# An expert tile loop of 39 equal tiles, run as 32 whole tiles and seven of half width

## The chip, the cores and the metric

The kernel runs on one core of a Trainium2 chip (trn2). The metric is the device time of one execution in microseconds, the median of repeated executions; lower is better. An execution that was profiled gives the trace.

## What is computed

The input `x` has 128 x 64 = 8192 tokens of 128 features, in fp32. Four residual blocks follow one another: a graph layer with LSTM windows, a mixture of 32 small experts with one expert per token, a spectral graph layer, and a mixture of eight experts with two experts per token. The change is in the last one:

```python
gate_logits = xf @ Wg + bg                       # 8192 tokens, E = 8
top_w, top_i = jax.lax.top_k(gate_logits, 2)
top_w = jax.nn.softmax(top_w, axis=-1)
w_dense = jnp.sum(jax.nn.one_hot(top_i, E) * top_w[..., None], axis=1)
for e in range(E):
    h = jax.nn.gelu(xf @ W1[e] + b1[e], approximate=False)       # 128 -> 512
    out = out + w_dense[:, e:e + 1] * (h @ W2[e] + b2[e])        # 512 -> 128
x = x + out
```

## The kernel before

The first three blocks run in order with the tokens in `X` in SBUF. While the third block runs, the last one is prepared group by group: VectorE finds each token's two experts and its row (`choices`, `places`), and GpSimd scatters each token's normalised row with its number, its choice and the gap of its two logits into the DRAM array `slots` (L535, 128 indirect DMAs). `slots` has 8192 rows for each expert, prefilled with rows that belong to no token. Every token goes to two experts, so 16384 rows are to be computed, in an order that only the data decides.

When all rows are counted, `tables` (L1255 to L1276, VectorE) makes from the eight counts a table `TAB` of 39 columns: for tile k the expert, and the first row in `slots`. A tile is 512 rows (`TILE`) of one expert. 39 tiles (`TILES1`) are enough for any split of the rows over the experts: 32 if all tiles were full, and one part-filled tile more for seven experts. The program always runs 39 tiles, whatever the counts are.

The work of one tile k, with the hidden size of 512 in four chunks (`C1`), runs over all engines:

- SP (`load_weights`, `load_side`, `load_rows`) reads the tile's expert and row from `TAB` and issues four loads: 512 KB of first weights into `W1T`, 512 KB of second weights into `W2T` (two buffers each), the biases `BT`, and 264 KB of token rows `XR`. The first weights of tile k may be issued when the first products of tile k-2 are done, the second weights when the second products of tile k-2 are done, and the rows when `shares` of tile k-3 is done.
- TensorE turns the rows (`turn_tile`, four transposes), and computes for each chunk the first product into `PS` and, three chunks later (`LAG`), the second product. A `product` (L1824) is three fp32r matmuls of 128 x 512, a high and a low part of each operand without the low-low term. Two tiles later `turn_back` turns the result (four transposes).
- ScalarE copies the high part (`high_part`, L1512), makes the Gelu of each chunk twice (L1523, L1524), and a Tanh of four columns.
- VectorE makes the low parts (L1313, L1352), the weights and target rows (`shares`, L1322 to L1325), adds the bias (`biased`, L1342) and applies the weights (`weighted`, L1335).
- GpSimd writes 128 result rows with each of four indirect DMAs into `shares_out` (L542).

TensorE's order is written out by chunks, with the waits that matter here:

```python
if c == 0:
    pe.wait_ge(S["f1", "xl"], k + 1)
    pe.wait_ge(S["f1", f"w1{k % 2}"], 16 * (k // 2 + 1))
```

After the last tile SP loads the two shares of each token, VectorE adds them to `X`, and SP stores the output.

Of the kernel before, what the change touches and what calls it, by code (L numbers as in the profile page):

```python
# [13 lines left out]
F32 = mybir.dt.float32  # L14
# [7 lines left out]
P = 128  # L22
# [6 lines left out]
RING = 4  # L29
# [55 lines left out]
def build(nc, xT, xrows, adj, adjT, wg, bg0, bg1, wihT, whhT, bih, bhh, rwT, rb, f0w1, f0b1, f0w2, f0b2,  # L85
          g1w, g1b1, g1b2, wgate, bgate, f1w1, f1w2, f1b, out):
    with ExitStack() as ctx:
# [33 lines left out]
        INSIDE = sb("INSIDE", [P, 2, TILES1, E1 + 1])  # L121
        SLOT = sb("SLOT", [P, GROUPS1, LISTS], mybir.dt.uint32)
        MEAN1, VAR1 = sb("MEAN1", [P, G1 * 4]), sb("VAR1", [P, G1 * 4])
        COUNT = sb("COUNT", [P, 4, E1 + 1])
        OVER = sb("OVER", [P, E1, 16])
        PAST = sb("PAST", [P, TILES1, E1 + 2])
        TABF = (EQ1[:, :, :].rearrange("p b e -> p (b e)")[:, 0:2 * TILES1].rearrange("p (a k) -> p a k", a=2))
        TAB = sb("TAB", [P, 2, TILES1], I32)
        WSIDE = sb("WSIDE", [P, 3, 4, 4])
        SEND = sb("SEND", [P, SENDS, 4], mybir.dt.uint32)  # L130
        PADDING = sb("PADDING", [P, 1920])
# [20 lines left out]
        iota_k1 = sb("iota_k1", [P, TILES1])  # L152
# [164 lines left out]

        GATES = (0, 2, 1, 3)
# [14 lines left out]
        def _(sp):  # L333
# [101 lines left out]
            sp.wait_ge(S["f1", "added0"], 16 * 4 * ((TILES1 + 1) // 2))  # L435
            sp.wait_ge(S["f1", "added1"], 16 * 4 * (TILES1 // 2))
# [12 lines left out]
        def _(pool):  # L449
# [19 lines left out]
            g.iota(iota_k1[:, :], [[1, TILES1]], base=0, channel_multiplier=0, allow_small_or_imprecise_dtypes=True)  # L469
# [52 lines left out]
            g.memset(PAST[:, :, E1 + 1:E1 + 2], 0.0)  # L522
            g.memset(COUNT[:, 1, 0:1], 0.0)
# [23 lines left out]
        def _(dve):  # L547
# [707 lines left out]
            def tables():  # L1255
                many, start, base, kind = (COUNT[:, n, :] for n in range(4))
                small(v.scalar_tensor_tensor(many[:, 0:E1], iota_9[:, 0:E1], -float(CAP), FIRST[:, :, LISTS], ALU.mult, ALU.add))
                small(v.tensor_tensor(OVER[:, :, :], many[:, 0:E1].unsqueeze(2).to_broadcast([P, E1, 16]),
                                      iota_j[:, :].unsqueeze(1).to_broadcast([P, E1, 16]), ALU.is_gt))
                small(v.tensor_reduce(many[:, 0:E1], OVER[:, :, :], AX.X, ALU.add))  # L1260
                small(v.tensor_tensor_scan(start[:, 1:E1 + 1], ones[:, 0:E1], many[:, 0:E1], 0.0, ALU.mult, ALU.add))
                v.tensor_scalar(kind, iota_9[:, :], float(E1 - 1), None, ALU.min)
                small(v.tensor_scalar(base, iota_9[:, :], float(CAP), None, ALU.mult))
                small(v.scalar_tensor_tensor(base, start, -float(TILE), base, ALU.mult, ALU.add))

                def per_tile(x):
                    return x.unsqueeze(1).to_broadcast([P, TILES1, E1 + 1])

                small(v.tensor_tensor(PAST[:, :, 0:E1 + 1], iota_k1[:, :].unsqueeze(2).to_broadcast([P, TILES1, E1 + 1]),
                                      per_tile(start), ALU.is_ge))  # L1270
                small(v.tensor_tensor(PAST[:, :, 0:E1 + 1], PAST[:, :, 0:E1 + 1], PAST[:, :, 1:E1 + 2], ALU.subtract))
                v.tensor_tensor(INSIDE[:, 0, :, :], PAST[:, :, 0:E1 + 1], per_tile(base), ALU.mult)
# [38 lines left out]
            def low_part(k):  # L1311
                dve.wait_ge(S["f1", "xh"], k + 1)
                v.tensor_tensor(XL[:, k % 2, :], PS[:, 0, :], XH[:, k % 2, :].bitcast(F32), ALU.subtract)\  # L1313
                 .then_inc(S["f1", "xl"], 1)

            def shares(k):
                is_first, gap, weight, place = (WSIDE[:, k % 3, n, :] for n in range(4))
                dve.wait_ge(S["f1", f"xr{k % 3}"], 16 * (k // 3 + 1))
                dve.wait_ge(S["f1", f"bt{k % 4}"], 16 * (k // 4 + 1))
                if k >= SENDS:  # L1320
                    dve.wait_ge(S["f1", f"added{k % 2}"], 16 * 4 * ((k - SENDS) // 2 + 1))
                small(v.tensor_scalar(is_first, XR[:, k % 3, :, CHOICE], BT[:, k % 4, 5:6], 0.5, ALU.is_equal, ALU.subtract))  # L1322
                v.tensor_tensor(gap, is_first, XR[:, k % 3, :, GAP], ALU.mult).then_inc(S["f1", "gs"], 1)
                small(v.scalar_tensor_tensor(place, is_first, -float(TOK), XR[:, k % 3, :, TOKEN], ALU.mult, ALU.add))
                v.scalar_tensor_tensor(SEND[:, k % SENDS, :], place, TOK / 2.0, spare_id[:, k % 2, :], ALU.add, ALU.min)\  # L1325
                 .then_inc(S["f1", "idx"], 1)

            def weighted(k):
                weight = WSIDE[:, k % 3, 2, :]
                dve.wait_ge(S["f1", "tanh"], k + 1)  # L1330
                small(v.tensor_scalar(weight, weight, 0.5, 0.5, ALU.mult, ALU.add))
                dve.wait_ge(S["f1", "back"], k + 1)
                if k >= 2:
                    dve.wait_ge(S["f1", f"added{k % 2}"], 16 * 4 * (k // 2))
                v.tensor_tensor(blocks(BACK[:, k % 2, :]), blocks(PS[:, 6 + k % 2, :]),  # L1335
                                weight.unsqueeze(2).to_broadcast([P, 4, P]), ALU.mult).then_inc(S["f1", "out"], 1)

            def biased(k):
                dve.wait_ge(S["f1", "used"], C1 * (k + 1))
                if k >= 2:  # L1340
                    dve.wait_ge(S["f1", "back"], k - 1)
                v.tensor_scalar(YF[:, k % 2, :], PS[:, 4 + k % 2, :], BT[:, k % 4, 4:5], None, ALU.add)\  # L1342
                 .then_inc(S["f1", "yf"], 1)

            low_part(0)
            for j in range(C1 * TILES1 + 6):
                k, c = j // C1, j % C1
                if k < TILES1:
# [3 lines left out]
                    v.tensor_tensor(HIDL[:, j % RING, :], NX[:, j % RING, :], HIDH[:, j % RING, :].bitcast(F32), ALU.subtract)\  # L1352
# [19 lines left out]
        def _(act):  # L1372
# [135 lines left out]
            def high_part(k):  # L1508
                act.wait_ge(S["f1", "xT"], k + 1)
                if k >= 2:  # L1510
                    act.wait_ge(S["f1", "hid"], C1 * (k - 1))
                a(XH[:, k % 2, :], PS[:, 0, :], ACT.Copy).then_inc(S["f1", "xh"], 1)  # L1512
# [3 lines left out]
            for j in range(C1 * TILES1):  # L1516
# [6 lines left out]
                a(HIDH[:, j % RING, :], PS[:, 1 + j % 3, :], ACT.Gelu, bias=BT[:, k % 4, c:c + 1])  # L1523
                a(NX[:, j % RING, :], PS[:, 1 + j % 3, :], ACT.Gelu, bias=BT[:, k % 4, c:c + 1]).then_inc(S["f1", "act"], 1)  # L1524
                if c == 0 and k + 1 < TILES1:
                    high_part(k + 1)
                if c == 1:
                    act.wait_ge(S["f1", "gs"], k + 1)
                    a(WSIDE[:, k % 3, 2, :], WSIDE[:, k % 3, 1, :], ACT.Tanh).then_inc(S["f1", "tanh"], 1)
# [3 lines left out]
        def _(pe):  # L1533
# [224 lines left out]
            def turned(out, src):  # L1758
                for q in range(4):
# [69 lines left out]
            def turn_tile(k):  # L1829
                pe.wait_ge(S["f1", f"xr{k % 3}"], 16 * (k // 3 + 1))  # L1830
                turned(PS[:, 0, :], XR[:, k % 3, :, :]).then_inc(S["f1", "xT"], 1)

            def turn_back(k):
# [3 lines left out]
                turned(PS[:, 6 + k % 2, :], YF[:, k % 2, :].rearrange("p (q d) -> p q d", q=4)).then_inc(S["f1", "back"], 1)  # L1837

            turn_tile(0)
            for j in range(C1 * TILES1 + 6):  # L1840
                k, c = j // C1, j % C1
                if k < TILES1:
# [6 lines left out]
                    product(PS[:, 1 + j % 3, :], W1T[:, k % 2, 0, cols], W1T[:, k % 2, 1, cols], XH[:, k % 2, :], XL[:, k % 2, :],  # L1849
# [4 lines left out]
                if 0 <= i < C1 * TILES1:  # L1854
                    k, c = i // C1, i % C1
                    cols = slice(c * P, (c + 1) * P)
                    if c == 0:
                        pe.wait_ge(S["f1", f"w2{k % 2}"], 16 * (k // 2 + 1))
                        if k >= 2:
                            pe.wait_ge(S["f1", "yf"], k - 1)  # L1860
                    pe.wait_ge(S["f1", "low"], i + 1)
                    product(PS[:, 4 + k % 2, :], W2T[:, k % 2, 0, cols], W2T[:, k % 2, 1, cols],
                            HIDH[:, i % RING, :], HIDL[:, i % RING, :], c == 0, c == C1 - 1).then_inc(S["f1", "used"], 1)
# [41 lines left out]
```

## Time and profile before

| | us |
|---|---|
| median of 3 runs | 1587.33 (1586.61 to 1589.1) |
| the profiled execution, its own time | 1588.17 |
| its span, first to last instruction | 1586.4 |
| last block's tile loop, first product to end of TensorE | about 1281 to 1538 |

The mean granted TensorE clock over the span is 0.861. The profile gives for each engine its busy time and what ended its idle time; the chain of waits follows the end of the kernel back to its start. Rows of its views stand below.

### The profile page before, as it was taken

Reading aid. Unit: us, or ns where it says so; the run is one execution under the profiler, and the core shown is the slowest. Engines: PE = TensorE matmul, PEld = TensorE weight load, DVE = VectorE, ACT = ScalarE, POOL = GpSimd, SP = SyncE. Lnnn points to the kernel's source line nnn. Section 1 sums busy time; section 2 is a strip of 40 time slices with the busy share of each in tenths; the row PEclk is TensorE's granted clock in tenths of the full one; section 3 lists DMA queues with packets and bytes.
Section 4 is the critical chain, followed back from the end, with each engine's and each line's share of the span. In section 5 each row is a group of like instructions: output and inputs, shape, how many; then the busy total and the mean of one; then the engine's idle time right before and its main releaser. Section 6 shows DMA issues by size and latency. Waiting matters only on the chain.

```text
span 1586.4 us, 20899 instructions
## 1 busy us (share of the span) xinstructions
PE 1286.2 (81%) x4822; PEld 802.8 (51%) x4822; DVE 1210.5 (76%) x6213; ACT 679.5 (43%) x1364; POOL 377.8 (24%) x401
## 2 busy tenths in 40 slices
PE   4767766888787878798999999998887179999970
PEld 3656653333454333576333333337776158878860
DVE  7888887988988789546999997855666248888864
ACT  2333324754454433222333333324334068888860
POOL 1000000000000011304400000000777626666660
PEclk8555556999999988888999999998888579999995
DMA  9339920000000000001300000000111257777749
GB/s 346 103 129 337 334 90 0 0 0 1 0 0 0 1 1 0 1 0 69 145 1 0 1 0 0 1 2 6 54 54 53 87 153 248 248 238 246 246 153 322
DMA packets 82506, 145.54 MB, mean 92 GB/s; under 512 B 17408, under 2 KB 57504, under 8 KB 81376
## 3 DMA queue, kind: packets, MB, share of 16 engines
q1 hardware_dynamic: 73312, 125.53, 24.4%
q0 software_dynamic: 9088, 18.89, 3.4%
q8 instruction: 30, 0.49, 0.1%
q14 instruction: 76, 0.62, 0.1%
HBM read 76.34 MB, written 67.99 MB: 91 GB/s over the span
## 4 chain that ended last, share of the span: by engine, by line
PE 60%; DVE 24%; POOL 5%; ACT 4%; issue 4%; DMA 2%; SPq 1%; ACTq 0%; POOLq 0%; DVEq 0%
PE PS L1732 8%; PE PS L1722 7%; PE PS L1669 6%; PE PS L1662 5%; PE PS L1825 4%; PE PS L1827 4%; PE PS L1826 4%; POOL slots L535 4%; PE PS L1724 3%; PE PS L1760 2%; PE PS L1605 2%; PE PS L1770 2%; PE PS L1701 1%; ACT SQ L1429 1%; PE PS L1546 1%
## 5 line engine op out<-in xcount | busy, mean ns | idle before, releaser
L1662 PE MATMUL PS<-Hh,WL 128*128 x504 | 213.3, 573 | 40.3 <-ACT CX L1429 20.6
L542 POOL DMA_INDIRECT shares_out<-NXT,SEND x156 | 159.7, 1024 | 116.2 <-DVE NXT L1335 78.3
L497 POOL TENSOR_TENSOR X<-X,Hh 128x512 f32<-128x512 f32 x16 | 26.1, 1665 | 631.6 <-DVE Hh L1003 631.6
L1662 PEld LDWEIGHTS PS<-Hh,WL 128*128 128x128 f32 x504 | 100.1, 202 | 147.9 <-issue 134.2
L1466 ACT ACTIVATE CX<-PS,B 128x512 f32<-128x512 f32 x128 | 87.3, 686 | 189.0 <-PE PS L1724 188.9
L1669 PE MATMUL PS<-NX,WL 128*128 128x512 f32 (+1 forms) x288 | 123.7, 576 | 29.0 <-DVE NX L1003 29.0
L535 POOL DMA_INDIRECT slots<-XROW,SLOT x128 | 123.1, 962 | 89.3 <-DVE SLOT L1252 47.0
L1732 PE MATMUL PS<-CX,W 128*128 128x512 f32 x256 | 141.9, 641 | 0.0
L1352 DVE TENSOR_TENSOR HIDL<-NX,HIDH 128x512 fp32r<-128x512 f32 x156 | 108.9, 698 | 42.6 <-ACT NX L1524 38.8
L1722 PE MATMUL PS<-Hh,W 128*128 (+1 forms) x256 | 133.2, 602 | 1.2 <-ACT WL L1447 0.9
L1523 ACT ACTIVATE HIDH<-PS,BT 128x512 fp32r<-128x512 f32 x156 | 107.7, 690 | 35.3 <-PE PS L1827 24.0
L1429 ACT ACTIVATE CX<-PS,BLS 128x512 f32<-128x512 f32 (+1 forms) x126 | 76.5, 635 | 96.3 <-PE PS L1669 62.7
L1429 ACT ACTIVATE SQ<-PS,BLS 128x512 f32<-128x512 f32 (+1 forms) x126 | 76.8, 640 | 69.1 <-PE PS L1669 60.1
L1524 ACT ACTIVATE NX<-PS,BT 128x512 f32<-128x512 f32 x156 | 106.3, 681 | 0.0
L1669 PEld LDWEIGHTS PS<-NX,WL 128*128 128x128 f32 x288 | 57.7, 204 | 90.8 <-issue 41.7
L1605 PE MATMUL PS<-QB,YQ 64*128 64x64 f32 (+42 forms) x128 | 38.8, 391 | 70.2 <-DVE QB L824 68.2
L1378 ACT ACTIVATE sc<-sc,eps_c 128x1 f32<-128x1 f32 (+1 forms) x63 | 18.6, 295 | 172.3 <-DVE sc L796 169.4
L518 POOL TENSOR_TENSOR X<-X,SQ 128x512 f32 x16 | 20.4, 1272 | 266.5 <-ACT SQ L1472 266.5
L1722 PEld LDWEIGHTS PS<-Hh,W 128*128 128x128 f32 x256 | 46.7, 190 | 63.8 <-issue 63.3
L1605 PEld LDWEIGHTS PS<-QB,YQ 64*128 64x128 f32 x128 | 30.3, 293 | 86.2 <-DVE QB L824 83.2
L1567 PE MATMUL PS<-MIX_A,SQ 128*128 128x128 f32 x256 | 63.7, 429 | 8.2 <-DVE SQ L584 7.6
L1825 PE MATMUL PS<-XH,W1T 128*128 128x512 f32 x156 | 65.9, 422 | 2.4 <-DVE XL L1313 1.4
(466 smaller groups left out, 3023.5 us busy)
## 6 DMA issues: line engine op xcount, KB each, us to landing
slots<-LG SPq DMA_DIRECT2D x30, 1188.0 KB, 15.1
W1T<-wsplit SPq DMA_DIRECT2D x39, 512.0 KB
W2T<-wsplit SPq DMA_DIRECT2D x39, 512.0 KB, 4.2
XR<-slots SPq DMA_DIRECT2D x39, 264.0 KB, 2.8
XROW<-shares_out SPq DMA_DIRECT2D x16, 512.0 KB, 7.8
X<-xT SPq DMA_DIRECT2D x4, 1024.0 KB, 10.3
W<-f1w SPq DMA_DIRECT2D x2, 2048.0 KB, 12.3
wsplit<-W1T SPq DMA_DIRECT2D x8, 512.0 KB, 2.7
```

The source lines that it names most:

```text
L535: g.indirect_dma_start(slots, bass.IndirectOffsetOnAxis(ap=SLOT[:, h, j:j + 1], axis=0), XROW[:, h * G1 + u, q, :], None).then_inc(S["f1", ...
L542: g.indirect_dma_start(shares_out, bass.IndirectOffsetOnAxis(ap=SEND[:, k % SENDS, q:q + 1], axis=0), BACK[:, k % 2, q * P:(q + 1) * P], N ...
L1352: v.tensor_tensor(HIDL[:, j % RING, :], NX[:, j % RING, :], HIDH[:, j % RING, :].bitcast(F32), ALU.subtract)\
L1429: last = a(GT[u][:, k, 0:cols], PS[:, 4 * u + k, 0:cols], ACT.Tanh if k == 2 else ACT.Sigmoid, bias=BLS[:, p - 1, k:k + 1])
L1523: a(HIDH[:, j % RING, :], PS[:, 1 + j % 3, :], ACT.Gelu, bias=BT[:, k % 4, c:c + 1])
L1524: a(NX[:, j % RING, :], PS[:, 1 + j % 3, :], ACT.Gelu, bias=BT[:, k % 4, c:c + 1]).then_inc(S["f1", "act"], 1)
L1605: mm(PS[:, 0, i:NODES], YQ[:, 0:1].broadcast_to([NODES, P]), QB[0:NODES, i:], start=True, stop=True)\
L1662: ins = mm(wide(PS[:, 4 * u + k, :], p), WIH[:, p - 1, k, :], window(p, i, u, t), start=True, stop=(t == 0))
L1669: mm(wide(PS[:, 4 * u + k, :], p), WHH[:, p - 1, k, :], wide(HS[:, u, :], p), start=False, stop=True).then_inc(L[p, "gate"], 1)
L1722: mm(PS[:, k % 4, :], W10[:, c, :], Hh[:, tok(g * GROUP + u)], start=True, stop=False)
L1732: mm(PS[:, 4 + u, :], W20[:, c, :], CX[:, j % 4, :], start=(c == 0), stop=False)\
L1825: mm(out, wh, xh, start=start, stop=False)
```

## The change

A tile is now either whole (512 rows) or half (`HALF_TILE`, 256 rows). 32 whole tiles and seven halves hold any split of the rows, and the loop still has 39 steps: `RUN` = 4 whole tiles, then a half, seven times over, and four whole tiles at the end. The half steps are k = 4, 9, 14, 19, 24, 29 and 34. `parts(k)` is 4 or 2 blocks of 128 rows; `wide_of(k)` is 512 or 256 columns. The same weights are loaded for a half as for a whole tile.

```diff
+HALF_TILE = TILE // 2
+FULLS = 2 * TOK // TILE
+HALVES = (2 * TOK + E1 * (HALF_TILE - 1)) // HALF_TILE - 2 * FULLS
+RUN = FULLS // (HALVES + 1)
+TILES1 = FULLS + HALVES
+PLACES = (HALVES + 1) * (RUN + 1)
...
+        def parts(k):
+            return (HALF_TILE if k % (RUN + 1) == RUN else TILE) // P
+
+        def wide_of(k):
+            return slice(0, parts(k) * P)
+
+        def sent_by(k):
+
+            return 16 * sum(parts(n) for n in range(k % 2, k + 1, 2))
...
-                sp.dma_start(XR[:, k % 3, :, :], slots[bass.ds(first, TILE), :].rearrange("(p q) c -> p q c", q=4))\
+                sp.dma_start(XR[:, k % 3, 0:parts(k), :],
+                             slots[bass.ds(first, parts(k) * P), :].rearrange("(p q) c -> p q c", q=parts(k)))\
...
-            g.memset(PAST[:, :, E1 + 1:E1 + 2], 0.0)
-            g.memset(COUNT[:, 1, 0:1], 0.0)
+            g.memset(PAST[:, :, :, E1 + 1:E1 + 2].rearrange("p a k e -> p (a k) e"), 0.0)
+            g.memset(COUNT[:, :, :], 0.0)
...
-                for q in range(4):
+                for q in range(parts(k)):
                     g.indirect_dma_start(shares_out, bass.IndirectOffsetOnAxis(ap=SEND[:, k % SENDS, q:q + 1], axis=0),
...
-                v.tensor_tensor(XL[:, k % 2, :], PS[:, 0, :], XH[:, k % 2, :].bitcast(F32), ALU.subtract)\
+                w = wide_of(k)
+                v.tensor_tensor(XL[:, k % 2, w], PS[:, 0, w], XH[:, k % 2, w].bitcast(F32), ALU.subtract)\
...
-                a(HIDH[:, j % RING, :], PS[:, 1 + j % 3, :], ACT.Gelu, bias=BT[:, k % 4, c:c + 1])
+                w = wide_of(k)
+                a(HIDH[:, j % RING, w], PS[:, 1 + j % 3, w], ACT.Gelu, bias=BT[:, k % 4, c:c + 1])
...
-                    product(PS[:, 1 + j % 3, :], W1T[:, k % 2, 0, cols], W1T[:, k % 2, 1, cols], XH[:, k % 2, :], XL[:, k % 2, :],
+                    w = wide_of(k)
+                    product(PS[:, 1 + j % 3, w], W1T[:, k % 2, 0, cols], W1T[:, k % 2, 1, cols], XH[:, k % 2, w], XL[:, k % 2, w],
                             True, True).then_inc(S["f1", "hid"], 1)
```

The same narrowing is applied in `shares`, `weighted`, `biased`, `high_part`, the second product and both turns, and the waits on `added0` and `added1` count two or four DMAs by `sent_by`. `tables` counts whole tiles and halves for each expert and places both kinds: an expert's rest of more than 256 rows takes a whole tile, a smaller one a half; whole tiles beyond 32 use pairs of half steps, and with fewer whole tiles the spare whole steps hold halves. A few of its new lines:

```diff
+                small(v.tensor_scalar(many[:, 0:E1], many[:, 0:E1], float(HALF_TILE), None, ALU.subtract))
...
+                v.tensor_scalar(in_runs(chosen)[:, :, 0:RUN], tile_in_turn[:, :, 0:RUN], total, None, ALU.is_lt)
...
+                small(v.tensor_tensor(whole[:, :, 0:E1 + 1], whole[:, :, 0:E1 + 1], per_place(base_whole), ALU.mult))
```

Three small constants (`tile_in_turn`, `tile_whole`, `tile_row`) replace `iota_k1` in GpSimd's start, and the unused `PADDING` shrinks.

TensorE around the end of the first half, from its last chunk's first product on, before (the names are the output, the moving or stationary operands and the moving columns; L1760 are the transposes):

```order
L1825 MATMUL PS<-XH,W1T 128x512
L1826 MATMUL PS<-XH,W1T 128x512
L1827 MATMUL PS<-XL,W1T 128x512
L1825 MATMUL PS<-HIDH,W2T 128x512
L1826 MATMUL PS<-HIDH,W2T 128x512
L1827 MATMUL PS<-HIDL,W2T 128x512
L1825 MATMUL PS<-XH,W1T 128x512
L1826 MATMUL PS<-XH,W1T 128x512
L1827 MATMUL PS<-XL,W1T 128x512
L1760 MATMUL PS<-ident,XR 128x128 x4
```

and the same ten rows now:

```order
L1892 MATMUL PS<-XH,W1T 128x256
L1893 MATMUL PS<-XH,W1T 128x256
L1894 MATMUL PS<-XL,W1T 128x256
L1892 MATMUL PS<-HIDH,W2T 128x256
L1893 MATMUL PS<-HIDH,W2T 128x256
L1894 MATMUL PS<-HIDL,W2T 128x256
L1892 MATMUL PS<-XH,W1T 128x512
L1893 MATMUL PS<-XH,W1T 128x512
L1894 MATMUL PS<-XL,W1T 128x512
L1827 MATMUL PS<-ident,XR 128x128 x4
```

Number and order of the matmuls are the same; 24 of each half step's are narrower, and because the second products run three chunks later they lie partly among the first products of the next tile.

SP where it loads a half's token rows, now; before, that size is 128x528 at every step and the rest reads the same:

```order
L401 TENSOR_LOAD TAB [waits f1_hid]
L401 ISA x2
L402 ISA
L402 DMA W1T<-wsplit 128x1024
L407 TENSOR_LOAD TAB [waits f1_idx,f1_yf]
L407 ISA x2
L408 ISA
L408 DMA BT<-bsplit 128x8
L420 TENSOR_LOAD TAB [waits f1_idx,f1_xT]
L420 ISA x2
L421 ISA
L421 DMA XR<-slots 128x264
```

Nothing moved in the queue: one load of rows is half as long, no weight load is gone.

## Rows read from the trace of the kernel before

**Rows 1.** The page: busy time of each engine, share of the span, instructions
```profile
PE 1286.2 (81%) x4822; PEld 802.8 (51%) x4822; DVE 1210.5 (76%) x6213; ACT 679.5 (43%) x1364; POOL 377.8 (24%) x401
```
**Rows 2.** Windows: length, busy us of PE, PEld, DVE, ACT, POOL; clock, DMA share, GB/s
```profile
1350.00:1400.00 50.00, 50.00 (x250) 40.86 (x249) 42.76 (x92) 43.79 (x77) 31.54 (x31) 1.00 0.79 243
1400.00:1450.00 50.00, 49.05 (x241) 39.72 (x240) 40.33 (x93) 42.48 (x76) 31.67 (x31) 1.00 0.77 240
1552.00:1586.00 34.00, 0.00 (x0) 0.00 (x0) 19.59 (x16) 0.00 (x0) 0.00 (x0) 0.50 1.03 368
```
**Rows 3.** Chain of waits, in order of time: start, length, what
```profile
1398.04 0.44 PE PS L1760 x4
...
1404.52 0.44 PE PS L1760 x4
```
**Rows 4.** Timeline of TensorE: start, length, line, tiles, shape, count
```profile
1403.65 0.39 PE L1825 MATMUL PS<-XH,W1T 128*128 128x512 f32 x1
1403.89 0.39 PE L1826 MATMUL PS<-XH,W1T 128*128 128x512 f32 x1
...
1135.97 1.85 PE L1812 MATMUL PS<-WGATE,NXT 128*128 128x8 f32 x16
```
**Rows 5.** Single lines of TensorE: duration ns min/median/max, first and last start
```profile
L1825 PEld LDWEIGHTS PS<-XH,W1T x156: 186/188/337, 1280.9 to 1532.7; 128*128 128x128 f32 x156
L1812 PEld LDWEIGHTS PS<-WGATE,NXT x128: 192/192/333, 1094.4 to 1235.8; 128*128 128x128 f32 x128
```
**Rows 6.** Groups in 1280 to 1540: busy us, mean ns, idle before and its releaser
```profile
L1352 DVE TENSOR_TENSOR HIDL<-NX,HIDH 128x512 fp32r<-128x512 f32 x156 | 108.9, 698 | 42.6 <-ACT NX L1524 38.8
L1523 ACT ACTIVATE HIDH<-PS,BT 128x512 fp32r<-128x512 f32 x156 | 107.7, 690 | 35.3 <-PE PS L1827 24.0
L1529 ACT ACTIVATE WSIDE<-WSIDE 128x4 f32<-128x4 f32 x39 | 7.9, 204 | 0.0
L1323 DVE TENSOR_TENSOR WSIDE<-WSIDE,XR 128x4 f32<-128x4 f32 x39 | 6.5, 167 | 1.3
```
**Rows 7.** Timeline of SP's queue: issues of one tile
```profile
1404.28 0.34 SPq L385 DMA_DIRECT2D W1T<-wsplit  x1
1405.44 0.34 SPq L391 DMA_DIRECT2D BT<-bsplit  x1
```
**Rows 8.** DMA view, 1280 to 1540: KB each, median us to landing; and BT's own range
```profile
W2T<-wsplit SPq DMA_DIRECT2D x38, 512.0 KB, 4.2
...
DMA to landing us min/median/max: 3.7/4.0/4.6
```
**Rows 9.** Timeline of the weight load and first matmul after it
```profile
1411.22 0.19 PEld L1825 LDWEIGHTS PS<-XH,W1T 128*128 128x128 f32 x1 [1.36 <-issue]
1411.25 0.47 PE L1825 MATMUL PS<-XH,W1T 128*128 128x512 f32 x1 [0.95 <-issue]
```
**Rows 10.** Waits of the weight loads in 1280 to 1540: total us, times, longest
```profile
PEld PS L1825 <- issue: 1.8, 3, 1.4
```
**Rows 11.** Timeline of VectorE in the table, of GpSimd's last scatter, of SP's loads
```profile
1242.52 0.17 DVE L1257 SCALAR_TENSOR_TENSOR COUNT<-iota,FIRST 128x8 f32<-128x8 f32 x1
1244.10 0.53 DVE L1269 TENSOR_TENSOR PAST<-iota_k,COUNT 128x351 f32<-128x351 f32 x1
1246.21 0.88 DVE L1274 TENSOR_REDUCE EQ<-INSIDE 128x78 f32<-128x702 f32 x1
1247.36 0.20 DVE L1276 CAST TAB<-EQ 128x78 int32<-128x78 f32 x1
...
1252.05 0.34 SPq L385 DMA_DIRECT2D W1T<-wsplit  x1
...
1272.58 0.96 POOL L535 DMA_INDIRECT slots<-XROW,SLOT  x1 [0.30 <-issue]
```
**Rows 12.** Timeline of GpSimd before the third block, and who waits for it
```profile
1060.60 0.20 POOL L522 MEMSET PAST<- 128x39 f32 x1
...
1060.69 0.21 POOL L524 MEMSET KEEPS<- 128x136 f32 x1
```

More of the change, by code:

```diff
@@ L468, in _ @@
             g.memset(PAD[:, :, TOKEN:TOKEN + 1], NO_TOKEN)
-            g.iota(iota_k1[:, :], [[1, TILES1]], base=0, channel_multiplier=0, allow_small_or_imprecise_dtypes=True)
+            for numbers, step, first, apart in ((tile_in_turn, 1, 0, [[1, HALVES + 1]]),
+                                                (tile_whole, 1, FULLS, [[1, (HALVES + 1) // 2], [0, 2]]),
+                                                (tile_row, TILE, FULLS * TILE, [[HALF_TILE, HALVES + 1]])):
+                g.iota(numbers[:, :, 0:RUN], [[step * RUN, HALVES + 1], [step, RUN]], base=0, channel_multiplier=0,
+                       allow_small_or_imprecise_dtypes=True)
+                g.iota(numbers[:, :, RUN], apart, base=first, channel_multiplier=0, allow_small_or_imprecise_dtypes=True)
             g.iota(iota_j[:, :], [[TILE, 16]], base=0, channel_multiplier=0, allow_small_or_imprecise_dtypes=True)
@@ L1255, in tables, with in_runs @@
             def tables():
-                many, start, base, kind = (COUNT[:, n, :] for n in range(4))
+                many, wholes, halves, first_whole, first_half, base_whole, base_half, kind = (COUNT[:, n, :] for n in range(8))
+                extra, short, ahead, lead = (BOUND[:, n:n + 1] for n in range(4))
+                whole, half = PAST[:, 0, :, :], PAST[:, 1, :, :]
+                chosen, in_turn, rows_in = (INDEX[:, n, :] for n in range(3))
+                def in_runs(x):
+                    return x.rearrange("p (a b) -> p a b", b=RUN + 1)
@@ L1266, in per_tile @@
[L1266 to L1272, printed above, removed]
@@ new lines, in tables @@
+                small(v.tensor_scalar(in_runs(in_turn)[:, :, RUN], tile_in_turn[:, :, RUN], lead, None, ALU.subtract))
+                v.tensor_tensor(in_runs(rows_in), in_runs(chosen), tile_row[:, :, :], ALU.mult)
+                v.tensor_tensor(whole[:, :, 0:E1 + 1], per_expert(tile_whole[:, :, :].rearrange("p a b -> p (a b)"), E1 + 1),
+                                per_place(first_whole), ALU.is_ge)
+                small(v.tensor_tensor(half[:, :, 0:E1 + 1], per_expert(in_turn, E1 + 1), per_place(first_half), ALU.is_ge))
@@ new lines, in tables @@
+                v.tensor_tensor(INSIDE[:, 0, :, :], whole[:, :, 0:E1 + 1], whole[:, :, 1:E1 + 2], ALU.subtract)
+                small(v.tensor_tensor(INSIDE[:, 1, :, :], half[:, :, 0:E1 + 1], half[:, :, 1:E1 + 2], ALU.subtract))
+                small(v.tensor_tensor(whole[:, :, 0:E1 + 1], INSIDE[:, 0, :, :], per_expert(chosen, E1 + 1), ALU.mult))
+                small(v.tensor_scalar(chosen, chosen, -1.0, 1.0, ALU.mult, ALU.add))
+                small(v.tensor_tensor(half[:, :, 0:E1 + 1], INSIDE[:, 1, :, :], per_expert(chosen, E1 + 1), ALU.mult))
@@ L1320, in shares @@
                 if k >= SENDS:
[L1321 to L1325, printed above, removed]
+                    dve.wait_ge(S["f1", f"added{k % 2}"], sent_by(k - SENDS))
+                small(v.tensor_scalar(is_first, XR[:, k % 3, q, CHOICE], BT[:, k % 4, 5:6], 0.5, ALU.is_equal, ALU.subtract))
+                v.tensor_tensor(gap, is_first, XR[:, k % 3, q, GAP], ALU.mult).then_inc(S["f1", "gs"], 1)
+                small(v.scalar_tensor_tensor(place, is_first, -float(TOK), XR[:, k % 3, q, TOKEN], ALU.mult, ALU.add))
+                v.scalar_tensor_tensor(SEND[:, k % SENDS, q], place, TOK / 2.0, spare_id[:, k % 2, q], ALU.add, ALU.min)\
                  .then_inc(S["f1", "idx"], 1)
             def weighted(k):
-                weight = WSIDE[:, k % 3, 2, :]
+                w, n = wide_of(k), parts(k)
+                weight = WSIDE[:, k % 3, 2, 0:n]
                 dve.wait_ge(S["f1", "tanh"], k + 1)
@@ L1756, in _, with turned @@
             pe.wait_ge(mixes_ready, 1)
-            def turned(out, src):
-                for q in range(4):
+            def turned(out, src, n=4):
+                for q in range(n):
                     last = nc.tensor.transpose(out[:, q * P:(q + 1) * P], src[:, q, 0:D], ident[:, :])
```

91 lines of the change are left out of this document (59 added, 32 removed).

## Prediction

> **What bounds the kernel now.** The page first: TensorE is busy 81% of the span, VectorE 76% [rows 1], an average over four blocks that says nothing yet on the changed loop. So next the windows inside that loop: in both 50 us windows TensorE is busy 49.05 to 50.00 of 50 us at a clock of 1.00, which is 2.4 GHz, with VectorE at 40 to 43, ScalarE at 42 to 44, GpSimd at 32 and the DMA engines at 0.77 to 0.79 [rows 2]. TensorE bounds the loop. The chain of waits agrees and gives the period: inside the loop it consists of TensorE alone, and the transposes that open one tile and the next stand at 1398.04 and 1404.52 [rows 3], 6.48 us apart. The timeline explains these 6.48 us: successive matmuls of 512 columns start 0.24 us apart (1403.65, 1403.89) [rows 4]; with 24 of them and two groups of four transposes of 0.44 us each [rows 3], (6.48 - 0.88)/24 = 0.233 us is one matmul. 39 x 6.48 = 253 us is the loop.
>
> Close behind stands something that the busy shares hide: the first weights of the next tile. SP issues W1T at 1404.28 and BT 1.16 us later [rows 7]; BT lands 4.0 us after its issue (3.7 to 4.6) [rows 8], in the same queue behind W1T, so I put W1T's landing at 1.16 + 4.0 = 5.16 us after its issue. It is needed when the next tile's first matmul is due, at 1403.65 + 6.48 = 1410.13, which is 5.85 us after the issue. The margin is 0.7 us. Once it was used up: that very load was late, and the weight load of the next tile stands at 1411.22 after an idle time whose releaser is given only as issue [rows 9]. Of all 39 tiles, three weight loads idled so, 1.8 us in all [rows 10].
>
> **The change, part by part.**
>
> *Matmuls.* In seven steps 24 matmuls have 256 moving columns in place of 512, and four transposes go. The trace has no fp32r matmul of 256 columns. From above: 0.233, the price at 512. From below: the 16 matmuls with 8 columns take 1.85 us together [rows 4], about 0.111 apart with the end of the last taken off, though their weight load is listed with 192 ns [rows 5]; and four transposes of 128 columns take 0.44, or 0.11 each [rows 3]. So about 0.11 is the floor under a 128 x 128 weight load, and 512 columns at 2.4 GHz are 0.213 with 0.020 on top. 256 columns then are 0.107 + 0.020 = 0.127, over the floor. A straight line from (128, 0.11) to (512, 0.233) gives 0.151 as the dear end; the cheap end is 0.111. I take 0.127, since 20 ns fits the only long matmul there is. Saved in a half: 24 x (0.233 - 0.127) + 0.44 = 2.99 us; 2.4 with the dear end, 3.4 with the cheap one.
>
> The Trainium skill ("TensorE: Matmul & The Clock Gate", Back-to-back issue gap) gives a sustained spacing of about 81 ns for 128 columns and 131 ns for 512, a flat line on which 256 columns cost about 98. The trace does not agree: it has 110 and 233. By the page a half would save an estimated 24 x 0.033 + 0.44, about 1.2 us.
>
> *The first weights.* No weight load is removed, and the loads keep their places in SP's queue; what shrinks is the time in which they must land. Between the issue of W1T for the tile behind a half and its first matmul lie 15 of the narrow matmuls: 12 of the half's four first products and 3 of its one second product that comes before. 15 x 0.106 = 1.6 us: 5.85 becomes 4.25, against a landing of 5.16, so TensorE waits 0.9 us. For the tile after that, again 15 narrow ones lie in between (the last 3 first products' matmuls, 12 of second products), but the 0.9 of the first wait comes on top: 5.16 against 5.16, no wait at the median. Delays do not average out against early landings, and a late weight load also makes the restart rougher (0.47 us for the first matmul, not 0.39 [rows 9, 4]), so I add 0.2. **1.1 us for each half.** Ends: none, if W1T lands as W2T does, in 4.2 us [rows 8]; or 1.16 + 4.6 - 4.25 = 1.5 plus the same 0.2, with BT's worst landing.
>
> The second weights W2T have the same 4.25 or more plus that wait, about 5.3, against 4.2 [rows 8]: no wait.
>
> The Trainium skill ("DMA: Bandwidth & Descriptors", Anatomy of one DMA) has a fixed 2.0 us plus bytes at 436 GB/s. For the two weight loads together, 1 MB, that is an estimated 4.4 us from W2T's issue, 3.3 from W1T's, and no wait at all. The trace shows 4.2 for W2T alone.
>
> *ScalarE and VectorE.* An ACTIVATE of 512 columns takes 690 ns and one of 4 columns 204; on VectorE 698 and 167 [rows 6]. 256 fewer columns save 0.24 and 0.27. A whole tile keeps ScalarE busy 43.79/50 x 6.48 = 5.7 us and VectorE 42.76/50 x 6.48 = 5.5 [rows 2]; with nine and seven instructions narrowed a half has 3.5 and 3.7. TensorE's half is 6.48 - 2.99 = 3.49 and with the wait 4.6, so both stay hidden. If the wait were gone, VectorE would be next, 0.2 us later. GpSimd has two DMA issues fewer of its four; it idles already.
>
> *The DMA engines.* 243 GB/s x 6.48 = 1.57 MB for a whole tile [rows 2]; a half drops 0.13 MB of rows and 0.13 of results: 1.31 MB. At the 368 GB/s of the last stage [rows 2] that is 3.6 us, under 4.6. So bandwidth is not the limit, time to landing is.
>
> *The table.* VectorE's 14 instructions from 1242.52 to 1247.56 become 38. 11 have 360 columns, priced by the 0.53 of 351 columns, one reduction 0.88 [rows 11], four at most 0.3, 22 about 0.2, with 0.04 between them: some 14 us, ending near 1256. SP's four loads behind it end their issue at 1252.39 before, so about 1261 now, and land by 1267. The scatter's last issue is at 1272.58 [rows 11], and no tile can start before that has landed. Cost nothing; the cover is 1272.6 - 1256 = 16 us for the table and some 6 for the loads, and beyond it the cost would be one to one.
>
> *Clears.* PAST grows from 39 to 80 elements and COUNT from 1 to 72, ahead of the signal that starts the third block. 0.20 for 39 strided elements, 0.21 for 136 [rows 12]: at most 0.1 us. The added constants at the start run while GpSimd has nothing else: nothing.
>
> **Sum.** 7 x (2.99 - 1.1) - 0.1 = 13.1 us. 1588.17 - 13.1 = 1575.1 for the profiled execution, which stood 0.84 above the median of the runs. For the median: **1574.2 us.**
>
> **Rivals.**
>
> *The loads keep up.* Then 7 x (2.99 - 0.2) = 19.5, with VectorE's 0.2: 1567.7. For it: W2T's 4.2, and only three gaps in 39 tiles [rows 10]. Against: BT's landing behind W1T, never under 3.7, which puts W1T at 4.9 or a little less. The skill's fixed-plus-bytes rule above would lead here. 0.15.
>
> *The narrow matmul is bound by its weight load.* The fp32r weight load is listed with 188 ns [rows 5]. If it paced the half, 24 x (0.233 - 0.188) + 0.44 = 1.5 saved, the window would shrink by 15 x 0.045 = 0.7 to 5.15, and the wait stay near 0.1: 7 x 1.4 = 9.9, 1577.3. Against: the 192 ns loads that run 0.111 apart [rows 4, 5]. The flat line of the skill's spacing would give about as much, 7 x 1.2 = 8.4. 0.15.
>
> *Late weights cost more than the half gives.* At step 4 and every fifth from there, the wait for W1T of the tile behind decides; it turns the sign when it passes 2.99 us, a landing over 4.25 + 2.99 = 7.2 us. The one late load landed 1411.22 - 1404.28 = 6.9 us after its issue [rows 7, 9]. If bunching made 8 us the rule, the wait would be 3.75 + 0.2, and 7 x 0.96 = 6.7 lost: 1594. Against: the bytes of a half fit easily, and 36 of 39 tiles follow without such a gap [rows 10]. 0.03.
>
> *The narrower steps are not there.* TensorE's order shows 256 columns in seven steps of an unconditional loop, so this has no chance of its own.
>
> A fall of TensorE's clock in the waits is no case either: the window from 1400 to 1450 holds the one late load and reads 1.00 [rows 2, 9].
>
> **How the numbers follow.** My forecast has 0.65, the three rivals 0.15, 0.15 and 0.03, and 0.02 is left for what I did not see. The cheap matmul without wait gives 7 x 3.4 = 24, 1563.5; the dear one with the long wait 7 x (2.4 - 1.7) = 4.9, 1582.4. Leaving a little out at both ends: 1565.5 to 1581. A measurement of this kernel tells from no change what exceeds 0.2%, 3.2 us. All but the slow rival lie beyond that: faster 0.94, within 0.2% 0.03, slower 0.03.
>
> **What would show it.** Right: matmuls of 256 columns about 0.127 apart; whole tiles still 6.48; the step behind a half with an idle time of about 1 us before its first weight load, released by a DMA or issue; the loop ended some 13 us earlier; the first tile's start unmoved at about 1281. Wrong: narrow matmuls 0.15 or more apart; no gap behind a half; a gap also before whole tiles far from one; TensorE waiting for VectorE's XL or bias; the first product moved later by the table.

## The result and the profile after

| | before | after |
|---|---|---|
| median | 1586.61 (1583.75 to 1589.1, 5 runs) | 1573.91 (1572.71 to 1577.3, 5 runs) |
| ratio | | 0.9923, 95% interval 0.9908 to 0.9937 |
| span of the profiled execution | 1586.4 | 1572.1 |

The change takes 12.7 us off. Forecast were 1574.2 us and 13.1 us less. Measured again later beside two other kernels (below), it took 9.2 us off (1585.61 to 1576.4): the ratio was 0.9949, interval 0.9929 to 0.9970. So the gain is 0.8% by the first comparison and 0.5% by the second; the two intervals share only 0.9929 to 0.9937.

The page after, its busy line, which answers to [rows 1]: the shares are within one point of those before.

```profile
PE 1266.0 (81%) x4794; PEld 788.3 (50%) x4794; DVE 1195.6 (76%) x6237; ACT 663.2 (42%) x1364; POOL 361.7 (23%) x392
```

The windows in the loop after, which answer to [rows 2] (length, busy us of PE, PEld, DVE, ACT and POOL, granted clock, DMA share, GB/s): TensorE is no longer busy all the time, though its granted clock stays at 1.00, and the DMA engines carry 250 and 256 GB/s where they carried 243 and 240.

```profile
1350.00:1400.00 50.00, 49.14 (x256) 40.56 (x255) 39.69 (x101) 42.78 (x83) 29.59 (x29) 1.00 0.78 250
1400.00:1450.00 50.00, 47.83 (x255) 39.42 (x254) 37.96 (x96) 42.01 (x82) 30.07 (x30) 1.00 0.80 256
```

What the idle time is shows in the timeline of TensorE, its weight loads and SP's queue at the half step 14 and the start of step 15 (start, length, line, tiles, shape; in brackets the idle time and what ended it). It answers to [rows 4, 7, 9].

```profile
1366.60 0.28 PE L1892 MATMUL PS<-XH,W1T 128*128 128x256 f32 x1
...
1366.71 0.28 PE L1893 MATMUL PS<-XH,W1T 128*128 128x256 f32 x1
...
1366.83 0.28 PE L1894 MATMUL PS<-XL,W1T 128*128 128x256 f32 x1
...
1367.24 0.34 SPq L402 DMA_DIRECT2D W1T<-wsplit  x1
...
1368.40 0.34 SPq L408 DMA_DIRECT2D BT<-bsplit  x1
...
1372.47 0.19 PEld L1892 LDWEIGHTS PS<-XH,W1T 128*128 128x128 f32 x1 [1.04 <-issue]
1372.50 0.47 PE L1892 MATMUL PS<-XH,W1T 128*128 128x512 f32 x1 [0.86 <-issue]
```

Three matmuls of 256 columns start within 0.23 us, about 0.117 apart. W1T of step 15 is issued at 1367.24, and its first weight load starts at 1372.47, 5.2 us later, after an idle time of 1.04 us. The same trace has a record of every DMA packet. The last 4096-byte packet of W1T ends at 1372.03, 0.44 us before that weight load starts. Behind all seven halves it is 0.39 to 0.45 us from W1T's last packet to the weight load, so these waits end with W1T's landing.

The waits of the weight loads over the loop, 1275 to 1530 (total us, times, longest), answer to [rows 10]. The wait of 37.2 us before the first tile, which ends with the first rows, and one of 0.2 are left out:

```profile
PEld PS L1892 <- issue: 7.7, 9, 1.2
PEld PS L1892 <- DVE XL L1374: 5.7, 8, 1.8
PEld PS L1827 <- DVE NXT L1407: 2.3, 4, 1.3
PEld PS L1892 <- DMA W2T<-wsplit: 1.0, 2, 0.6
```

The waits named issue, at the first matmul of a tile, rose from 1.8 us in three to 7.7 us in nine. Six of the nine stand behind the first six halves, 0.87 to 1.23 us each, and one of 0.17 behind the last, whose W1T was there 4.3 us after its issue. The other two, 0.25 and 0.91 us, stand before tiles 9 and 36. Of the eight waits for VectorE's XL two belong to the start of the loop; the other six stand before the second tile behind a half, 0.30 to 0.76 us. In three of those six XL had been ready for 0.17 to 0.71 us, so there the wait ended with the weights and not with XL.

The groups of both widths in the same stretch (busy us, mean ns of one, idle before), which answer to [rows 6]. Half the columns take 0.22 us off an ACTIVATE, and 0.27 off the VectorE instruction, whose mean at 512 columns is 687 ns here.

```profile
L1590 ACT ACTIVATE HIDH<-PS,BT 128x512 fp32r<-128x512 f32 x128 | 88.3, 690 | 31.7 <-PE PS L1894 25.2
...
L1590 ACT ACTIVATE HIDH<-PS,BT 128x256 fp32r<-128x256 f32 x28 | 13.3, 474 | 6.1 <-PE PS L1894 5.2
...
L1418 DVE TENSOR_TENSOR HIDL<-NX,HIDH 128x256 fp32r<-128x256 f32 x28 | 11.7, 418 | 5.2 <-ACT NX L1591 5.2
```

The table and its surroundings, timelines of VectorE, SP and GpSimd, which answer to [rows 11]: first and last instruction of the table, a wide one and the reduction, SP's last load behind it, the last scatter issue.

```profile
1242.65 0.17 DVE L1293 SCALAR_TENSOR_TENSOR COUNT<-iota,FIRST 128x8 f32<-128x8 f32 x1
...
1247.17 0.53 DVE L1321 TENSOR_TENSOR PAST<-tile_whole,COUNT 128x360 f32<-128x360 f32 x1
...
1253.13 0.90 DVE L1334 TENSOR_REDUCE EQ<-INSIDE 128x80 f32<-128x720 f32 x1
...
1254.30 0.35 DVE L1336 CAST TAB<-EQ 128x80 int32<-128x80 f32 x1
...
1259.04 0.34 SPq L402 DMA_DIRECT2D W1T<-wsplit  x1
...
1271.36 0.96 POOL L558 DMA_INDIRECT slots<-XROW,SLOT  x1 [0.31 <-issue]
```

The table now takes 12.0 us and ends 16.7 us before the last scatter is issued. The clears before the third block, and who waits for them, answer to [rows 12]; the last line is that of the kernel before:

```profile
1061.10 0.27 POOL L545 MEMSET PAST<- 128x80 f32 x1
1061.22 0.21 POOL L546 MEMSET COUNT<- 128x72 f32 x1
...
1061.83 3.78 PE L1852 MATMUL PS<-X,mean_w 128*128 128x512 f32 x4 [1.23 <-POOLq L549]
...
1061.18 3.78 PE L1785 MATMUL PS<-X,mean_w 128*128 128x512 f32 x4 [1.09 <-POOLq L526]
```

**Where the 14.3 us between the two spans are.** The first product starts at 1279.65, before at 1280.95: 1.3 us. In the thirteen profiled executions told of here it lies between 1278.2 and 1281.0, once at 1286.5, so this is variation in what goes before. From there to the last tile's first product it is 233.66 us, before 247.20: 13.5 us. What follows takes 58.8 us, before 58.3.

Step lengths are the surest measure of the loop. They are worked out from the timeline, as the time from one step's first product to the next one's, and averaged over the seven places. With halves, the step ahead of a half is 6.25, shorter by the half's two missing transposes, and so is the one two behind (+2) if nothing waits. In the kernel before, one of the seven places holds its one late load, a step of 7.60; without it that mean is 6.48. In four of the rows below, +2 holds one long step 36 (told of at the end), which adds 0.15 to 0.31 to that mean:

```
                              half   +1     +2     +3     first to last step
before (all whole)            6.64   6.49   6.48   6.48   247.20
after                         5.72   5.87   6.36   6.47   233.66
after, again                  5.86   5.75   6.41   6.50   234.26
products wide                 6.47   6.47   6.29   6.49   242.78
products 128 columns          5.49   5.98   6.36   6.48   232.74
half of W1T's bytes           4.98   6.17   6.57   6.49   232.05
third W1T buffer              4.79   5.85   6.42   6.47   227.32
third W1T and W2T buffer      4.76   5.62   6.69   6.46   227.24
the same, again               4.75   5.63   6.53   6.47   226.30
```

### The profile page after: what moved, and what is told of

The parts are those of the page before. It is cut to its first block, busy times and chain, and to the rows that moved or that the text cites. A ratio compares the mean times of both kernels' runs of the same rounds, so it can differ in the third digit from the quotient of the medians.

```text
span 1572.1 us, 20858 instructions
## 1 busy us (share of the span) xinstructions
PE 1266.0 (81%) x4794; PEld 788.3 (50%) x4794; DVE 1195.6 (76%) x6237; ACT 663.2 (42%) x1364; POOL 361.7 (23%) x392
## 4 chain that ended last, share of the span: by engine, by line
PE 60%; DVE 24%; POOL 5%; ACT 4%; issue 4%; DMA 2%; SPq 1%; ACTq 0%; POOLq 0%; DVEq 0%
PE PS L1799 8%; PE PS L1789 7%; PE PS L1736 6%; PE PS L1729 6%; PE PS L1892 4%; POOL slots L558 4%; PE PS L1893 4%; PE PS L1894 4%; PE PS L1791 3%; PE PS L1827 2%; PE PS L1672 2%; PE PS L1837 2%; PE PS L1768 1%; ACT SQ L1495 1%; PE PS L1613 1%
## 5 line engine op out<-in xcount | busy, mean ns | idle before, releaser
L565 POOL DMA_INDIRECT shares_out<-NXT,SEND x142 | 142.7, 1005 | 119.5 <-DVE NXT L1398 75.8
L1418 DVE TENSOR_TENSOR HIDL<-NX,HIDH 128x512 fp32r<-128x512 f32 (+1 forms) x156 | 98.9, 639 | 50.3 <-ACT NX L1591 50.1
L1590 ACT ACTIVATE HIDH<-PS,BT 128x512 fp32r<-128x512 f32 (+1 forms) x156 | 101.6, 651 | 37.8 <-PE PS L1894 30.4
L1591 ACT ACTIVATE NX<-PS,BT 128x512 f32<-128x512 f32 (+1 forms) x156 | 100.7, 645 | 0.0
L1892 PE MATMUL PS<-XH,W1T 128*128 128x512 f32 (+1 forms) x156 | 63.6, 408 | 8.4 <-issue 6.4
```

What stands on the lines that cost most here:

```text
L1418: v.tensor_tensor(HIDL[:, j % RING, w], NX[:, j % RING, w], HIDH[:, j % RING, w].bitcast(F32), ALU.subtract)\
L1590: a(HIDH[:, j % RING, w], PS[:, 1 + j % 3, w], ACT.Gelu, bias=BT[:, k % 4, c:c + 1])
L1591: a(NX[:, j % RING, w], PS[:, 1 + j % 3, w], ACT.Gelu, bias=BT[:, k % 4, c:c + 1]).then_inc(S["f1", "act"], 1)
L1892: mm(out, wh, xh, start=start, stop=False)
```

## The experiments

Each was compared with the kernel before on the same chip.

**A third buffer for the first weights.** A tensor W1C in place of most of PADDING, and each load one tile earlier at its place in SP's queue:

```diff
-        PADDING = sb("PADDING", [P, 1200])
+        W1C = sb("W1C", [P, 2, H1], F32R)
+        PADDING = sb("PADDING", [P, 176])
...
                     sp.wait_ge(S["f1", "hid"], C1 * (k - 1))
-                    load_weights(k, 0)
+                    if k + 1 < TILES1:
+                        load_weights(k + 1, 0)
```

> The change with a third buffer for the first weights (in the unused PADDING), so that each first-weight load is issued one tile earlier, at the same place of SP's queue. Landing theory (the wait behind a half is the time from issue to landing of W1T against a shortened window): the gaps of about 1 us before the first weight load behind each half and the small ones one tile later go, some 1.2 to 1.4 us for each of seven halves, and the time falls from 1573.9 to about 1565 (1563 to 1568). VectorE theory (XL or the bias of the tile behind the half comes late anyway): TensorE waits about as long, now for VectorE, 1571 to 1574. Bandwidth theory (the 16 engines cannot carry the weights of a half in its time): the wait only moves, 1571 to 1574.

Measured: 1571.0 us (1567.46 to 1572.31), ratio 0.9905 (0.9883 to 0.9927). The half step fell from 5.72 to 4.79 us, no wait named issue is left at a first product, and the loop is 6.3 us shorter. So the wait behind a half was the landing of W1T, which speaks against VectorE and against bandwidth at this place. But the median fell by about 3 us and not by 9. The profiled execution, 1567.46, is the fastest of its four; the other three took 1570.4 to 1572.3. The intervals of the two ratios overlap, so it is the steps that show the gain and not the medians. The step behind stayed at 5.85, because the second weights are now late, as the waits of the weight loads show:

```profile
PEld PS L1902 <- DMA W2T<-wsplit: 3.8, 7, 0.9
PEld PS L1902 <- DVE XL L1384: 3.3, 4, 1.8
```

**The table alone.** All steps 512 wide; half steps also compute 256 rows that belong to others.

```diff
         def parts(k):
-            return (HALF_TILE if k % (RUN + 1) == RUN else TILE) // P
+            return TILE // P
```

> The change with every step run 512 wide: the new table, the new constants and clears stay, no step is narrower. It leaves the narrowing out, so that half steps also compute 256 rows that belong to a neighbour or to nobody. If the table and the clears cost nothing, as predicted: the time of the kernel before, ratio 1.000 within 0.002, table 38 instructions of some 14 us and the first product not later. If the table were on the path: 8 us more than before, about 1595.

Measured: 1585.29 us, ratio 1.0001 (0.9986 to 1.0017), steps of 6.47, first product at 1279.56. The table and the clears cost nothing that can be measured.

**Wide products, the rest narrow.**

```diff
-                    w = wide_of(k)
+                    w = slice(0, TILE)
                     product(PS[:, 1 + j % 3, w], W1T[:, k % 2, 0, cols], W1T[:, k % 2, 1, cols], XH[:, k % 2, w], XL[:, k % 2, w],
```

(the second product alike)

> The change with all products 512 columns wide again, while ScalarE, VectorE, the rows, the transposes and the result DMAs of a half stay narrow; the second 256 columns are left over from an earlier tile and are used by nobody. TensorE theory: only the four transposes of each half are saved, 7 x 0.44 = 3 us, about 1583 to 1584, ratio about 0.998. If ScalarE or VectorE paced the half steps, the time would stay near 1574.

Measured: 1582.75 us, ratio 0.9969 (0.9954 to 0.9985). The five steps around a half take 31.98 us in place of 32.40, and the difference of 0.42 is that of the four transposes, 0.44. TensorE alone carries the gain; narrowing ScalarE and VectorE gives nothing by itself.

**The halves in a row.** The same table, the places run in another order, so 16 whole, seven halves, 16 whole:

```diff
+        ORDER = WHOLE_PLACES[:16] + HALF_PLACES + WHOLE_PLACES[16:]
...
-                e = sp.value_load(TAB[0:1, 1, k:k + 1], min_val=0, max_val=E1 - 1)
+                e = sp.value_load(TAB[0:1, 1, ORDER[k]:ORDER[k] + 1], min_val=0, max_val=E1 - 1)
```

> The change with the same table, but the 39 places run in another order: 16 whole, the seven halves in a row, 16 whole. Landing theory: with two weight buffers a load is issued when the tile before last has finished its first products, so between halves one period cannot be shorter than SP's 0.75 us, the landing of about 5.2 and minus a product, 5.4 to 5.9 us: seven halves save about 0.8 us each and 1 or 2 us more at the ends, 1578 to 1581. Bandwidth theory: a half carries 1.31 MB, at 368 GB/s 3.6 to 4.2 us a half, 1567 to 1571. If the place of the halves did not matter: 1574.

Measured: 1577.85 us, ratio 0.9948 (0.9931 to 0.9965). The seven halves last 5.36, 5.58, 5.61, 5.17, 6.56, 4.23 and 6.60 us. Their mean of 5.59 is the landing theory's period, far from the 3.6 to 4.2 of bandwidth; single steps are not, and the two longest hold waits of 2.3 and 1.9 us for the second weights, for which that theory had no term. Both weights are late there:

```profile
PEld PS L1896 <- DMA W2T<-wsplit: 6.0, 4, 2.3
...
PEld PS L1896 <- issue: 5.1, 5, 1.4
```

This is also the one trace in which the granted clock falls inside the loop, to 0.50 from 1397.3 to 1400.7. TensorE had just waited twice, 0.81 and 1.38 us; a wait of 2.31 us some seven us later brought no such fall (window, busy times as above, granted clock, DMA share, GB/s):

```profile
1395.00:1400.00 5.00, 3.21 (x15) 3.04 (x16) 2.54 (x10) 2.10 (x6) 3.29 (x4) 0.73 0.89 291
```

The step that holds it, the fourth, takes 5.17 us, less than its neighbours, so the mean does not rest on it; what it cost in all was not measured.

**Three buffers for both weights.** A tensor W2C laid over a table of the eigenvalue part that is dead by then, and the second-weight loads one tile earlier too.

```diff
-                if k >= 1:
-                    load_weights(k, 1)
+                if 1 <= k < TILES1 - 1:
+                    load_weights(k + 1, 1)
```

> The change with a third buffer for both the first and the second weights, each load issued one tile earlier at its old place in SP's queue. Landing theory: the waits that came back in the run with a third first-weight buffer (second weights landing late, 3.8 us over seven tiles) go as well, so that five tiles take 29.1 to 29.4 us (TensorE's own work) and the time falls 1 to 3 us below that run, about 1568. Bandwidth theory: the waits only move again, 1571. VectorE theory: small waits for XL or the bias take their place, under 0.3 us a half, 1569.

Measured: 1567.59 us, ratio 0.9881 (0.9860 to 0.9902). The step behind a half is 5.62, and no wait for either weight is left. VectorE's waits of 0.31 to 0.65 us for XL stand there instead, so the landing theory and the VectorE theory each hold in part. The intervals of this ratio and of that with one third buffer overlap, and the two loops are equally long in the traces; without step 36, this one is 1.3 us shorter. In this trace one whole step near the end, 36, takes 8.53 us; see below.

**The kernel before with a third buffer for the first weights**, the same edit.

> The kernel before, with the third buffer for the first weights. Landing theory: whole tiles have a margin of about 0.7 us, so nothing is to be had, ratio 1.000 (the one late load of about 1 us may go). If the buffer itself gained something apart from the halves: 0.997 or less.

Measured: 1588.32 us, ratio 0.9997 (0.9982 to 1.0012); every step from the third on is 6.48 or 6.49, and the one late load is gone. A whole tile needs no earlier load.

**Products of 128 columns in the half steps.** The other 128 of a half's 256 columns are left over from earlier tiles.

```diff
-                    w = wide_of(k)
+                    w = slice(0, TILE if parts(k) == 4 else P)
```

> The change with the products of a half step 128 columns wide in place of 256, all else as in the change; three quarters of a tile's columns are left over from earlier tiles. It measures what sets the spacing of narrow matmuls. If the weight load is the floor: spacing stays at 0.11 to 0.117 us, as for 256 columns, and the time at about 1573. If the moving columns set it: spacing 0.06 to 0.08, with the freed time lost again in longer waits for W1T.

Measured: one run, 1572.7 us. The timeline of TensorE in a half step:

```profile
1368.02 0.27 PE L1893 MATMUL PS<-XH,W1T 128*128 128x128 f32 x1
1368.13 0.28 PE L1894 MATMUL PS<-XL,W1T 128*128 128x128 f32 x1
```

They start 0.11 us apart, against 0.117 with twice the columns, so a narrower tile would give TensorE almost nothing more. That this floor is the weight load's, and not a fixed price of a matmul, is shown in the trace of the kernel before: the first two of the 16 matmuls with 8 columns start 0.031 us apart (1135.968 and 1135.999), while the weight loads keep to 0.111 and 0.112 us (1135.859, 1135.970, 1136.082), and the other matmuls follow at the pace of the loads. At 256 columns the matmul has all but reached that floor.

**Half of W1T's bytes for the tile behind a half.** Its low parts are left over from two tiles before.

```diff
+                a = 1 if w == 0 and k and parts(k - 1) == 2 else 2
-                sp.dma_start((W1T, W2T)[w][:, k % 2, :, :].bitcast(F32),
+                sp.dma_start((W1T, W2T)[w][:, k % 2, 0:a, :].bitcast(F32),
```

> The change, but the first-weight load of the tile behind each half brings only the high parts, 256 KB in place of 512; the low parts are left over from two tiles before. If bytes in the queue set the landing: W1T lands some 0.8 us earlier (256 KB at 315 GB/s), the wait behind a half falls from about 1.0 to 0.2 us, and the time to about 1568. If a fixed time sets it: the wait stays at 1 us and the time at 1574.

Measured: 1572.24 us (1569.25 to 1574.66), ratio 0.9904 (0.9879 to 0.9929). The half step fell by 0.73 us, to 4.98: bytes in the queue are part of the landing, as expected of them. The time did not fall to 1568, since the next step rose from 5.87 to 6.17. The W1T of the second tile behind a half is issued 6.1 us after the half's start in both traces, whether TensorE waits longer or shorter in between, so the wait behind the half had also given this load time to land.

**The change and the three buffers once more, on one chip.**

> The changed kernel as it is, for a comparison on one chip with the next two. 0.992 of the kernel before, about 1574.

Measured: 1576.4 us (1572.98 to 1583.43, 8 runs), ratio 0.9949 (0.9929 to 0.9970), so less of a gain than the 0.992 expected.

> The change with three buffers for both weights, once more beside the change. If the gain is real: 0.988 to 0.989 of the kernel before, 5 to 6 us under the change, and five tiles again 29.3 to 29.7 us in place of 30.5.

Measured: 1566.38 us (1565.22 to 1569.47), ratio 0.9883 (0.9863 to 0.9904), 10 us under the change here and 6 us by the first measurements. The steps agree with the first trace: five of them take 29.63 us, against 30.77 with the change measured beside it. This version beats both kernels. The waits of its weight loads that are left are VectorE's:

```profile
PEld PS L1906 <- DVE XL L1388: 5.8, 9, 1.8
PEld PS L1841 <- DVE NXT L1421: 4.3, 8, 1.4
```

**Three buffers and the halves in a row**, both edits together.

> Three buffers for both weights, and the seven halves in a row in the middle. With a load issued one tile earlier the landing no longer sets the period of halves in a row. Queue theory: SP needs about 1.15 us for each of its four issues, so no tile can be shorter than 4.6 us; seven halves save 1.9 each, 13 us, about 1573. Bandwidth theory: 1.31 MB at 368 GB/s, 3.6 to 4.2 us a half, 1567 to 1570. Landing theory unchanged (nothing gained by the buffers in a row): 1578 as with two buffers.

Measured: 1576.49 us, ratio 0.9945 (0.9923 to 0.9967). The seven halves take 4.52, 4.09, 5.28, 5.45, 5.08, 4.96 and 5.80 us, 5.03 on average, 0.56 less than with two buffers. The run times do not show this gain: the ratio with two buffers is 0.9948, well inside this interval. The timeline of SP's queue has its issues without a pause but one per tile:

```profile
1392.64 0.34 SPq L417 DMA_DIRECT2D W2T<-wsplit  x1
1393.76 0.34 SPq L417 DMA_DIRECT2D W1C<-wsplit  x1
1394.92 0.34 SPq L423 DMA_DIRECT2D BT<-bsplit  x1
1396.91 0.34 SPq L436 DMA_DIRECT2D XR<-slots  x1
1398.04 0.34 SPq L417 DMA_DIRECT2D W2C<-wsplit  x1
```

From W2T to W2C it is 5.4 us: three issues follow after 1.12 to 1.16 us each, and the rows' issue after 1.99, since it waits for VectorE's `shares`; from 1385 to 1415 the weight loads wait only for VectorE and ScalarE, and the DMA engines carry 275 GB/s. So in a row, SP's queue and VectorE set the pace, not landing and not bandwidth, as this one trace reads. The 4.6 us were meant as a bound and used as the price. They are not quite a bound either, since one half took 4.09, and 1573 was 3 us too low. How much is SP's and how much VectorE's was not taken apart.

## Why the prediction was right, point by point

*What bounds the loop*: right. TensorE paced whole tiles (6.47 to 6.48 us in every trace), and narrowing everything else gave only the transposes (31.98 us for five steps, against 32.40).

*The narrow matmul*: 0.117 us, not 0.127; the interval from 0.111 to 0.151 held it. The 0.020 us that the prediction put on top of 0.213 at 512 columns, and kept at 256, are 0.010 there (0.117 - 0.107). TensorE's own saving is the sum over the four shortened steps without waits, from the run with three buffers for the half (6.48 - 4.75 = 1.73) and its best step behind (6.48 - 5.52 = 0.96), and 0.22 for each turn: 3.13 us, against 2.99.

*The wait for W1T*: right in cause and place. The first six of the seven weight loads start 4.97 to 5.39 us after W1T's issue, against the landing of 5.16 set down; the window is shortened by 15 narrow matmuls, and the six waits are 0.87 to 1.23 us. Too small in size: 5.72 - 4.75 = 0.97 in the half step, 5.87 - 5.52 = 0.35 in the next and 0.10 in the one after, 1.4 us against 1.1. The narrower matmul shortens the window by 15 x (0.233 - 0.117) = 1.74 and not 1.6. The second wait, put at zero for the median, is 0.35 in the mean and 0.17 in the median, because the landing is not 5.16 every time: before tiles 6 and 21 W1T's last packet ends 5.5 and 5.2 us after its issue, before tile 15 it is 4.8. Not all of the 1.4 is the weights': with both of them early, five steps take 29.47 us without the long step 36, against 30.68 with the change, so the weights cost 1.2 us a half and VectorE 0.2.

*The sum*: 3.13 - 1.42 = 1.7 us a half against 1.89. Both terms were low, and they partly cancel. Seven halves give 12.0 us; the late load of the trace of before, about 1.1 us, is absent from the trace after, which is most of why that pair shows 13.5. So the 13.1 forecast is a little high for the loop, and the agreement of the medians, 12.7 against 13.1, is in part luck: the second measurement gave 9.2.

*The second weights*: no wait was forecast. The trace has 1.0 us in two. The forecast leaned on W1T's wait: with it 5.3 us were left for a landing of 4.2, without it only 4.25, and 3.8 us of waits appear as soon as W1T's are gone.

*ScalarE, VectorE, the DMA engines*: hidden, as said, and VectorE is next, as said: with both weights early, 0.2 us a half remains, for the bias and XL, which is the 0.2 set down. Two of the signs set down for being wrong are there in small: with the change, TensorE's weight loads wait 0.30 to 0.32 us for XL before three tiles (11, 16 and 26), in steps of 5.55 us where 5.52 is the best, and one waits 0.25 us before tile 9, far from a half. That the bandwidth is not the limit is shown by the third buffers, with which the same bytes no longer make TensorE wait.

*The table and the clears*: the table takes 12.0 us where I had 14, and costs nothing. The clears: TensorE idles 1.23 in place of 1.09 us for them, 0.14 against at most 0.1.

*The rivals.* "The loads keep up" is refused by the waits behind the halves; its time, 1567.7, is that of the three buffers (1567.59 and 1566.38), which make it true. The weight load listed with 188 ns does not pace the narrow matmuls, which start 0.117 us apart. Late weights never reached the 7.2 us that would have turned the sign: the longest time from W1T's issue to its use behind a half is 5.39 us. The Trainium skill ("TensorE: Matmul & The Clock Gate", Back-to-back issue gap) gives 131 ns as the sustained spacing at 512 columns and 81 at 128; the estimate made from it, 98 ns at 256, gives a saving of some 1.2 us a half. The runs do not agree: 0.233 us at 512 columns, 0.117 at 256, and a saving of 3.1. The Trainium skill ("DMA: Bandwidth & Descriptors", Anatomy of one DMA) gives its 2.0 us plus bytes at 436 GB/s as a fit to DMAs of GpSimd's path, while SP issues these; the estimate made from it, 3.3 us after W1T's issue, stands against 5.2 measured.

**Open.** In four of the traces here the loop has one long whole step at the same place, 36: 7.32, 7.64, 8.53 and 7.48 us where 6.3 to 6.4 are normal. In the one with 7.64, that of half of W1T's bytes, the wait is 1.43 us before the next tile's first product; in the other three it stands before `turn_back`, 1.26 to 2.40 us for VectorE. In the one with 8.53 VectorE waits 2.18 us for result DMAs, and GpSimd has an idle time of 2.7 us named issue some us earlier, which also stands in the trace of the change (2.46). What holds GpSimd up there was not tried.

## What to carry to other kernels

When work per tile shrinks and the loads do not, price the loads against the shorter window: take the time from issue to landing from the trace, and count the instructions that fill the window, for the tile after and for the one behind it too. A third buffer is worth nothing while the old window holds (ratio 0.9997 for the kernel before); once it doesn't, it takes the wait away, but the next load in the same queue may come late in its place, and here both weights needed one. A tile can be halved as long as the matmul stays above the floor of its weight load, which here is all but reached at 256 columns (0.117 us, against 0.111 at 128).

## What was not expected of the hardware

An fp32r matmul of 512 columns costs 0.233 us in a stream, of 256 columns 0.117 and of 128 columns 0.111, the last two hardly different. A wait can help: the time that TensorE waited for one load was also given to the next, so that the 0.73 us by which a half step fell returned 0.43 over it and the next step. The granted clock fell to 0.50 for 3.4 us in the run with the halves in a row, after waits of 0.81 and 1.38 us; in every other trace it is 1.00 from 5 us behind the first product to the last one.
